# Local-attention stage: gates in ScalarE's banks, values queued behind the gelus, query and key products directly behind the scores

## The chip, the cores and the metric

One core of one Trainium2 chip. A core has TensorE (PE; PEld is its weight load), VectorE (DVE), ScalarE (ACT), GpSimd (POOL) and SyncE (SP), which here only issues DMAs. The metric is the device time of the whole kernel in microseconds (us), the median over runs.

## The reference, cut to what matters

The kernel is a decoder of twelve blocks (attention, cross attention, feed-forward, four times), each followed by a layernorm. The change touches the sixth block alone, `L1_ffn`: six layers of windowed attention plus a gated feed-forward part, on 4 batches of 256 tokens of 128 features.

```python
def attn_layer(x, Wqkv, qs, ksc, Wo):          # x here is shift_tokens(x)
    q, k, v = split(x @ Wqkv)                  # 16 heads of 64
    q, k = l2norm(q) * qs, l2norm(k) * ksc
    q = q * cos * scale + rotate_half(q) * sin * scale
    k = k * cos / scale + rotate_half(k) * sin / scale
    return local_attention(q, k, v) @ Wo       # windows of 32 see 64 keys
def ffn_layer(x, g, bln, W1, b1, W2, b2):      # x here is shift_tokens(x)
    xn = layernorm(x) * g + bln
    a, gate = split(xn @ W1 + b1)              # 341 features each
    return a * gelu(gate) @ W2 + b2
# six times: x = x + attn_layer(...); x = x + ffn_layer(...)
```

## The kernel before

The stage is a software pipeline over 24 *units* (6 layers x 4 batches, `Unit`). Each engine walks its own written list, the plan, once for each body k from -2 to 25 (`l1_ffn_run`); bodies 2 to 21 are a hardware loop of 5 rounds with 4 bodies each. Body k holds the scores and weights of unit k and its attended values. A step of kind PROJECT belongs to unit k+1, one of kind FEED to unit k-1, and a prime (') moves a step to one unit earlier. So `p0` in body k is unit k+1's, `y1` unit k-1's, `gate01'` unit k-2's.

A unit has eight *items* c (pairs of heads), and a body eight *sections*, one to an item. The steps:

- TensorE: `B` puts the mask into the two score banks 0 and 1, `S` adds the scores (32 small matmuls); `T` transposes the weights p of one item and the attended values `att` of an earlier one into bank 4; `G` is only waits, `V` the values (32 small matmuls, banks 2 and 3); `p0` to `p7` are the query and key products (128 x 512, banks 6 and 7 in turn), `p8` to `p11` the value products (bank 5); `t0` to `t7` transpose normalised queries and keys (bank 5). The feed-forward part: `y1` (Wo, 16 matmuls), `mean`, `var`, `spread` (layernorm statistics), `gate` and `value` (the halves of W1, 3 chunks each), `y2` (W2).
- ScalarE: `X` exponentials, `c` copies bank 4 to `l1fb_both`, `q` squares a product, `e` copies a transposed query or key, `v` a value product, `gelu`.
- VectorE: `max` of the scores, `inv` reciprocal of the sums (L3409), `att` (L3414), `r` the rotation of a product (L3391, L3394 twice), its sum of squares (L3396) and a floor on it, the *clamp* (L3398), and the small steps `x1`, `centre`, `vareps`, `diag`, `xn`, `g`, `x2`, `tab` (tables of a new layer), `xs` (shifted input of unit k+2).
- GpSimd: `n`, three instructions for each product: add, power, multiply (L3340, L3342, L3344), and `root` (L3349) once a unit.

A step starts when its predecessors' semaphores allow (`after`) and everything ahead of it on its own engine has been issued. Bank reuse is guarded the same way: `p_u` waits for `rot_(u-2)`, `B_c` for `X_(c-1)`, `G_c` for `c_c` and `att_(c-1)`. The plans of before:

```python
PE_PLAN = """G6' B0 V6' S0 t4' gate01' T7' gate2'    G7' B1 V7' S1 t5' T0 p0 value01' p1    G0 B2 V0 S2 t6' T1 p2 y2' p8    G1 B3 V1 S3 t7' T2 p3 y1 p9
             G2 B4 V2 S4 t0 T3 p4 mean p10       G3 B5 V3 S5 t1 T4 p5 var p11          G4 B6 V4 S6 t2 T5 p6          G5 B7 V5 S7 t3 T6 p7 spread""".split()
DVE_PLAN = """inv6' att6' max0 r7' tab    inv7' att7' max1 g2' r0 g0' g1'    inv0 att0 max2 r1 x2'    inv1 att1 max3 r2 x1
              inv2 att2 max4 r3 centre    inv3 att3 max5 r4 vareps           inv4 att4 max6 r5 diag xs    inv5 att5 max7 r6 xn""".split()
ACT_PLAN = """e4' X0 c7' gelu0' gelu1' gelu2'    e5' X1 c0 q0 q1    e6' X2 c1 q2 v8    e7' X3 c2 q3 v9
              e0 X4 c3 q4 v10    e1 X5 c4 q5 v11    e2 X6 c5 q6    e3 X7 c6 q7""".split()
POOL_PLAN = """n6'    n7'    n0    n1    n2    n3 root    n4    n5""".split()
```

Of the kernel before, what the change touches and what calls it, by code (L numbers as in the profile page):

```python
# [3172 lines left out]
PROJ_BANK = lambda u: 6 + u % 2  # L3173

# [4 lines left out]


PE_PLAN = """G6' B0 V6' S0 t4' gate01' T7' gate2'    G7' B1 V7' S1 t5' T0 p0 value01' p1    G0 B2 V0 S2 t6' T1 p2 y2' p8    G1 B3 V1 S3 t7' T2 p3 y1 p9
             G2 B4 V2 S4 t0 T3 p4 mean p10       G3 B5 V3 S5 t1 T4 p5 var p11          G4 B6 V4 S6 t2 T5 p6          G5 B7 V5 S7 t3 T6 p7 spread""".split()
DVE_PLAN = """inv6' att6' max0 r7' tab    inv7' att7' max1 g2' r0 g0' g1'    inv0 att0 max2 r1 x2'    inv1 att1 max3 r2 x1
              inv2 att2 max4 r3 centre    inv3 att3 max5 r4 vareps           inv4 att4 max6 r5 diag xs    inv5 att5 max7 r6 xn""".split()
ACT_PLAN = """e4' X0 c7' gelu0' gelu1' gelu2'    e5' X1 c0 q0 q1    e6' X2 c1 q2 v8    e7' X3 c2 q3 v9
              e0 X4 c3 q4 v10    e1 X5 c4 q5 v11    e2 X6 c5 q6    e3 X7 c6 q7""".split()
POOL_PLAN = """n6'    n7'    n0    n1    n2    n3 root    n4    n5""".split()


def l1_ffn_layers(nc, chip, f):  # L3190

# [625 lines left out]
```

## Time and profile before

| | us |
|---|---|
| median of 3 runs | 2754.36 (2754.32 to 2757.46) |
| the profiled execution: its time | 2755.87 |
| its span, first to last instruction | 2753.8 |
| the local-attention stage in it | 749 to 1957 |
| PE / PEld / DVE / ACT / POOL busy, whole span | 2283 / 1363 / 1519 / 1098 / 923 |

The stage repeats: the order of the matmuls and their distances are nearly the same in every body, so one body can be read for all. Below, an *interval* is the distance from the start of one group to the start of the next on the same engine, which is what a step takes of an engine; the durations in the rows include a pipelined end and are some hundredths longer.

### The profile page before, as it was taken

To read this page: it belongs to the slowest core of one execution; us is meant where nothing else is said; L and a number is where in the kernel's file an instruction comes from. 1 tells how busy PE (TensorE), PEld (TensorE's weight loads), DVE (VectorE), ACT (ScalarE), POOL (GpSimd) and SP (SyncE) were. 2 spreads that over 40 slices of the span, in tenths; PEclk is the share of its full clock that TensorE was granted. 3 is DMA by queue.
4 is the path that set the end of the run, shared out by engine and by line. 5 is a ranking of instruction groups with operands and counts; after the bars stand their busy time and mean duration, and the time that the engine had idled before them with its cause. 6 is when DMAs were issued, how large, how long until landed. Compare 5 with 4: busy or idle time off the path is not lost. (4 is left out here: it accounts for less than half of the span.)

```text
span 2753.8 us, 62410 instructions
## 1 busy us (share of the span) xinstructions
PE 2283.4 (83%) x24591; PEld 1362.7 (49%) x24643; DVE 1519.4 (55%) x3524; ACT 1097.8 (40%) x2452; POOL 923.2 (34%) x807
## 2 busy tenths in 40 slices
PE   4979998699578888787887878878598897898998
PEld 2446666354435555555554555545355444454443
DVE  3544544474487766767676676765364223473333
ACT  1324451254155545555555555554152011164221
POOL 2010000101296766666666666664100002000000
PEclk8989999898789999999998999998797798698999
DMA  1100000000110112012011011100000110100010
GB/s 58 26 27 1 1 1 1 16 3 2 43 36 23 45 31 49 20 31 53 15 45 39 23 38 39 36 24 16 8 10 1 31 30 0 24 2 25 23 35 19
DMA packets 57697, 65.37 MB, mean 24 GB/s; under 512 B 8957, under 2 KB 37285, under 8 KB 57396
## 3 DMA queue, kind: packets, MB, share of 16 engines
q1 hardware_dynamic: 54900, 58.86, 8.3%
q8 instruction: 206, 3.38, 0.5%
q10 hardware_dynamic: 2496, 2.36, 0.3%
q14 instruction: 95, 0.78, 0.1%
HBM read 33.26 MB, written 0.52 MB: 12 GB/s over the span
## 5 line engine op out<-in xcount | busy, mean ns | idle before, releaser
L3340 POOL TENSOR_TENSOR l1fb_qk<-l1fb_qk,l1fb_r 128x512 f32<-128x512 f32 x192 | 249.4, 1299 | 302.2 <-DVE l1fb_r L3394 300.7
L3342 POOL TENSOR_TENSOR l1fb_rinv<-l1fb_ssq,neghalf 128x8 f32<-128x8 f32 x192 | 317.5, 1653 | 14.2
L3530 PE MATMUL ps<-l1fb_wqkv,l1fb_xs 128*128 128x512 f32 x384 | 223.3, 668 | 4.8 <-DMA l1fb_wqkv<-in_L_ffn_Wqkv 4.2
L3344 POOL TENSOR_TENSOR l1fb_qk<-l1fb_qk,l1fb_rinv 128x512 f32<-128x512 f32 x192 | 200.4, 1044 | 15.1
L3493 ACT ACTIVATE l1fb_p<-ps,l1fb_shift 128x64 f32<-128x64 f32 x768 | 177.7, 320 | 44.7 <-DVE l1fb_shift L3404 44.4
L3581 PE MATMUL ps<-l1f_band,ident_b 128*128 128x128 bf16 x384 | 56.7, 232 | 158.9 <-DVE l1fb_g L3453 96.8
L3391 DVE TENSOR_TENSOR l1fb_qk<-ps,l1fb_turn_tab 128x512 f32<-128x512 f32 x192 | 131.1, 683 | 78.3 <-ACT l1fb_sq L3473 78.3
L3581 PEld LDWEIGHTS ps<-l1f_band,ident_b 128*128 128x128 bf16 x384 | 24.1, 99 | 291.8 <-issue 239.6
L3562 PE MATMUL ps<-ident,l1fb_qk 128*128 128x128 f32 x768 | 138.8, 308 | 9.2 <-POOL l1fb_qk L3344 8.4
L3394 DVE TENSOR_TENSOR l1fb_r<-ps,l1fb_turn_tab 128x256 f32<-128x256 f32 x384 | 143.3, 415 | 0.0
L3479 ACT ACTIVATE l1fb_kT<-ps 128x512 f32<-128x512 f32 x96 | 57.4, 598 | 209.4 <-PE ps L3562 209.4
L3473 ACT ACTIVATE l1fb_sq<-ps 128x512 f32<-128x512 f32 x192 | 116.6, 623 | 47.3 <-PE ps L3530 43.6
L3398 DVE TENSOR_TENSOR l1fb_ssq<-l1fb_ssq,l1fb_tiny 128x8 f32<-128x8 f32 x192 | 131.2, 683 | 6.6
L3396 DVE TENSOR_REDUCE l1fb_ssq<-l1fb_sq 128x8 f32<-128x512 f32 x192 | 129.8, 676 | 0.0
L3612 PE MATMUL ps<-ident,l1fb_p 128*128 128x128 f32 x384 | 88.4, 315 | 46.8 <-DVE l1fb_att L3414 38.0
L3588 PE MATMUL ps<-l1fb_kT,l1fb_qT 64*32 64x64 f32 x6144 | 118.6, 236 | 7.4 <-issue 7.3
L3501 ACT ACTIVATE l1fb_both<-ps 128x512 f32<-128x512 f32 (+1 forms) x193 | 119.0, 617 | 9.6 <-PE ps L3612 9.6
L3409 DVE RECIPROCAL l1fb_rden<-ps 128x4 f32<-128x4 f32 x192 | 35.0, 183 | 148.5 <-PE ps L3597 136.7
L475 DVE TENSOR_REDUCE l3x_nm<-ps 128x1 f32<-128x512 f32 x128 | 82.7, 686 | 58.4 <-PE ps L356 58.2
L3479 ACT ACTIVATE l1fb_qT<-ps 128x512 f32<-128x512 f32 x96 | 57.3, 596 | 142.2 <-PE ps L3562 142.2
L3485 ACT ACTIVATE l1fb_v<-ps 128x512 f32<-128x512 f32 x96 | 57.4, 598 | 137.4 <-PE ps L3545 137.0
L2828 DVE TENSOR_TENSOR l3f_mid<-ps,l3f_act 128x512 f32<-128x512 f32 x64 | 44.2, 691 | 118.1 <-PE ps L2988 78.2
(712 smaller groups left out, 5358.9 us busy)
## 6 DMA issues: line engine op xcount, KB each, us to landing
l1fb_v<-l1fb_v SPq DMA_DIRECT2D x48, 260.0 KB, 4.4
l1fb_v<-l1fb_v SPq DMA_DIRECT2D x48, 195.0 KB, 3.8
l1fb_wqkv<-in_L_ffn_Wqkv SPq DMA_DIRECT2D x24, 256.0 KB, 2.7
l3f_w<-in_L_ffn_W SPq DMA_DIRECT2D x21, 256.0 KB, 3.4
l2f_w<-in_L_ffn_W SPq DMA_DIRECT2D x16, 256.0 KB, 3.1
l1fb_wqkv<-in_L_ffn_Wqkv SPq DMA_DIRECT2D x6, 512.0 KB, 6.6
l1fb_wo<-in_L_ffn_Wo SPq DMA_DIRECT2D x6, 512.0 KB, 4.0
l1fb_w<-in_L_ffn_W SPq DMA_DIRECT2D x6, 341.0 KB, 3.2
```

What stands on the lines that cost most here:

```text
L3340: nc.gpsimd.tensor_tensor(w.qk[:, u, :], w.qk[:, u, :], w.r2[:, u % 2, :], ALU.add).then_inc(*w.unit_norm.end(f"add{u}"))
L3342: nc.gpsimd.tensor_tensor(w.rinv[:, u, :], w.ssq[:, u, :], chip.neghalf[:, 0:8], ALU.pow).then_inc(*w.unit_norm.end(f"rinv{u}"))
L3344: nc.gpsimd.tensor_tensor(heads(w.qk[:, u, :]), heads(w.qk[:, u, :]), w.rinv[:, u, :].unsqueeze(2).to_broadcast([P, 8, FFN_DH]), ALU.mult) ...
L3391: nc.vector.tensor_tensor(r1, src, tab(0, slice(0, DH)), ALU.mult)
L3394: last = nc.vector.tensor_tensor(r2[:, :, o], src[:, :, other], tab(1, o), ALU.mult)
L3396: nc.vector.tensor_reduce(w.ssq[:, u, :], heads(w.sq[:, u % 2, :]), AX.X, ALU.add).then_inc(*w.rot.end(f"ssq{u}"))
L3398: nc.vector.tensor_tensor(w.ssq[:, u, :], w.ssq[:, u, :], fp(w.tiny), ALU.max).then_inc(*w.rot.end(f"clamp{u}"))
L3493: last = nc.scalar.activation(w.p[:, c % 2, q, j, :], ps[:, SCORE_BANK + j, q * SEEN:(q + 1) * SEEN], ACT.Exp, bias=w.shift[:, c, j, q:q + 1])
L3501: nc.scalar.activation(w.both[:, ITEMS * x.odd + c, parts, :], ps[:, ITEM_BANK, :].rearrange("p (k t) -> p k t", k=2)[:, parts, :], ACT.Copy)\
L3530: nc.tensor.matmul(ps[:, PROJ_BANK(u), :], w.xs[:, x.odd, q * P:(q + 1) * P], w.wqkv[:, col:col + 512], start=True, stop=True)\
L3562: last = nc.tensor.transpose(ps[:, TURN_BANK, c * S + q * P:c * S + (q + 1) * P], w.qk[:, even + q, at:at + P], chip.ident[:, :])
L3588: last = nc.tensor.matmul(ps[at:at + EDGE, SCORE_BANK + j, q * SEEN:(q + 1) * SEEN], w.qT[rows, x.odd, c, EDGE * n:EDGE * (n + 1)], w.kT[r ...
```

## The change

All four plans are rewritten, the order of the items stays. The attended values are transposed two items later instead of one (`BEHIND`). The feed-forward products move to the unused right halves of banks 2 and 3 (`FED`), except the three gates, which go to banks 4 and 5, whose readers are on ScalarE; the values of the gate are computed behind the gelus. `p_c` stands directly behind `S_c`, and VectorE rotates `r_(c-1)` in section c instead of `r_c`. Inside `r` the sum of squares and the clamp come first, the clamp is a `tensor_scalar` with a constant instead of a `tensor_tensor` with a tile of constants, and GpSimd takes the power before the add. The two token shifts (`xs` and `x1s`) and the square of the centred input move from VectorE to ScalarE (`xs`, `shift`, `dsq`).

```diff
+FED = {"y1": (3, 1), "mean": (3, 1), "var": (2, 1), "spread": (2, 1), "gate0": (4, 0), "gate1": (5, 0), "gate2": (5, 1),
+       "value0": (2, 1), "value1": (3, 1), "value2": (2, 1), "y2": (2, 1)}      # (bank, half)
+BEHIND = 2
+PE_PLAN = """B0 S0 p0 T7' G6' t4' V6' t5' spread'    B1 S1 p1 G7' T0 V7' gate'    B2 S2 p2 G0 T1 V0 t6' p8 value0'    B3 S3 p3 T2 G1 t7' V1 p9 value2'
+             B4 S4 p4 T3 G2 t0 V2 y1    B5 S5 p5 T4 G3 t1 V3 y2' mean    B6 S6 p6 T5 G4 t2 V4 p10 var    B7 S7 p7 T6 G5 t3 V5 p11""".split()
+DVE_PLAN = """max0 inv6' att6' r7' tab    xn' max1 inv7' att7' r0    max2 inv0 att0 r1    g0' g1' max3 inv1 att1 r2
+              g2' max4 inv2 att2 r3    x1 max5 inv3 att3 r4    x2' centre max6 inv4 att4 r5    vareps max7 inv5 att5 r6 diag""".split()
+ACT_PLAN = """X0 e4' c7' q0 e5'    X1 c0 q1 gelu0' gelu1' gelu2'    X2 c1 q2 e6' v8    X3 c2 e7' q3 v9
+              X4 c3 e0 q4    X5 shift c4 e1 q5    X6 dsq c5 e2 q6 v10    X7 c6 e3 q7 v11 xs""".split()
+POOL_PLAN = """n7'    n0    n1    n2    n3    n4    n5    root n6""".split()
...
     def unit_norm(x, u):                                  # GpSimd
+        after(eng, w.rot, f"clamp{u}", x)
+        nc.gpsimd.tensor_tensor(w.rinv[:, u, :], w.ssq[:, u, :], chip.neghalf[:, 0:8], ALU.pow)...
         after(eng, w.rot, f"rot{u}", x)
         nc.gpsimd.tensor_tensor(w.qk[:, u, :], w.qk[:, u, :], w.r2[:, u % 2, :], ALU.add)...
-        after(eng, w.rot, f"clamp{u}", x)
-        nc.gpsimd.tensor_tensor(w.rinv[:, u, :], w.ssq[:, u, :], chip.neghalf[:, 0:8], ALU.pow)...
...
     def rotate(x, u):                                     # VectorE
         after(eng, w.sqs, f"sq{u}", x)
+        nc.vector.tensor_reduce(w.ssq[:, u, :], heads(w.sq[:, u % 2, :]), AX.X, ALU.add)...
+        after(eng, w.rot, f"ssq{u}", x)
+        nc.vector.tensor_scalar(w.ssq[:, u, :], w.ssq[:, u, :], 1e-24, None, ALU.max)...
...                                                        # then the three products, as before
-        nc.vector.tensor_reduce(w.ssq[:, u, :], heads(w.sq[:, u % 2, :]), AX.X, ALU.add)...
-        after(eng, w.rot, f"ssq{u}", x)
-        nc.vector.tensor_tensor(w.ssq[:, u, :], w.ssq[:, u, :], fp(w.tiny), ALU.max)...
...
+    def moved_on(dst, src):                               # ScalarE: xs (next_input) and x1s (residual_moved)
+        nc.scalar.activation(dst[0:DH, :], src[0:DH, :], ACT.Copy)
+        return nc.scalar.activation(dst[DH:P, 1:S], src[DH:P, 0:S - 1], ACT.Copy)
...
     def odd_window(x, u):                                 # TensorE: p8 to p11 follow the copies of bank 5
-        elif m >= 2:
-            after(eng, w.turned, f"e{m - 2}", x)
+            after(eng, w.turned, f"e{6 + m}", x.past(1))  # p8: e6', p9: e7'
+        else:
+            after(eng, w.turned, f"e{m}", x)              # p10: e2, p11: e3
...
     def weights_turned(x, c):                             # TensorE: T
-        after(eng, w.att_made, f"att{(c - 1) % ITEMS}", before)
+        after(eng, w.att_made, f"att{(c - BEHIND) % ITEMS}", before)
+        if c == 1:
+            after(eng, w.gelu, "gelu0", x.past(2))        # bank 4 held gate0
...
     def attended(x):                                      # TensorE: y1
-        after(eng, w.att_made, "att1", x.past(-1))
-        after(eng, w.norm, "x2", x.past(1))
+        after(eng, w.att_made, "att2", now)               # VectorE reads banks 2 and 3
...
+    def gates(x):
+        after(eng, w.made, "xn", x)
+        after(eng, w.turned, "e5", now)
+        chunk("gate", 1)
+        chunk("gate", 2)
+        eng.wait_ge(*w.kept.done("c0", now.t))            # bank 4
+        chunk("gate", 0).then_inc(*w.feed.end("gate"))
     def chunk_values(x, which):
+        after(eng, w.gelu, f"gelu{which or 1}", x)
+        after(eng, w.att_made, "att1" if which else "att0", now)
+        if which:
+            after(eng, w.made, "g1", x)
     def out(x):                                           # y2
-        after(eng, w.att_made, "att0", x.past(-2))
+        after(eng, w.made, "g2", x)
+        after(eng, w.att_made, "att3", x.past(-2))
```

## Rows read from the trace of the kernel before

**Rows 1.** Timeline of POOL, the root of four units: start us, us, idle before.

```profile
943.95 0.70 POOL L3349 TENSOR_TENSOR l1fb_rstd<-l1fb_rstd,neghalf 128x2 f32<-128x2 f32 x1 [1.68 <-DVE l1fb_rstd L3435]
...
1039.76 0.70 POOL L3349 TENSOR_TENSOR l1fb_rstd<-l1fb_rstd,neghalf 128x2 f32<-128x2 f32 x1 [1.65 <-DVE l1fb_rstd L3435]
1093.54 0.70 POOL L3349 TENSOR_TENSOR l1fb_rstd<-l1fb_rstd,neghalf 128x2 f32<-128x2 f32 x1 [1.68 <-DVE l1fb_rstd L3435]
1141.80 0.70 POOL L3349 TENSOR_TENSOR l1fb_rstd<-l1fb_rstd,neghalf 128x2 f32<-128x2 f32 x1 [1.68 <-DVE l1fb_rstd L3435]
```

**Rows 2.** Windows, one body: busy of PE, PEld, DVE, ACT, POOL, granted clock, DMA.

```profile
1302.36:1350.58 48.22, 39.24 (x666) 25.40 (x667) 34.98 (x86) 25.52 (x65) 32.52 (x26) 0.93 0.10 23
```

**Rows 3.** Timeline of PE: B2 after a wait, then section 3 (B, V, S, t, T, p, y1, p9).

```profile
1315.92 0.39 PE L3581 MATMUL ps<-l1f_band,ident_b 128*128 128x128 bf16 x2 [4.09 <-DVE l1fb_g L3453]
...
1323.33 0.28 PE L3581 MATMUL ps<-l1f_band,ident_b 128*128 128x128 bf16 x2
1323.55 0.46 PE L3597 MATMUL ps<-l1fb_v,l1fb_both 64*32 64x65 f32 x32
1323.81 0.59 PE L3588 MATMUL ps<-l1fb_kT,l1fb_qT 64*32 64x64 f32 x32
1324.34 0.66 PE L3562 MATMUL ps<-ident,l1fb_qk 128*128 128x128 f32 x4
1324.90 0.44 PE L3612 MATMUL ps<-ident,l1fb_p 128*128 128x128 f32 x2
...
1325.39 1.02 PE L3530 MATMUL ps<-l1fb_wqkv,l1fb_xs 128*128 128x512 f32 x2
1326.25 3.62 PE L3621 MATMUL ps<-l1fb_both,l1fb_wo 128*128 128x256 f32 x16
1329.80 1.08 PE L3545 MATMUL ps<-l1fb_wqkv,l1fb_xs 128*64 128x512 f32 x4
```

**Rows 4.** Timeline of DVE in the same section; the last row is two sections on.

```profile
1324.13 0.18 DVE L3409 RECIPROCAL l1fb_rden<-ps 128x4 f32<-128x4 f32 x1 [1.22 <-PE ps L3597]
1324.42 0.42 DVE L3414 TENSOR_TENSOR l1fb_att<-ps,l1fb_rden 128x256 f32<-128x256 f32 x1
...
1325.09 0.68 DVE L3391 TENSOR_TENSOR l1fb_qk<-ps,l1fb_turn_tab 128x512 f32<-128x512 f32 x1
1325.69 0.75 DVE L3394 TENSOR_TENSOR l1fb_r<-ps,l1fb_turn_tab 128x256 f32<-128x256 f32 x2
1326.35 0.68 DVE L3396 TENSOR_REDUCE l1fb_ssq<-l1fb_sq 128x8 f32<-128x512 f32 x1
1327.06 0.75 DVE L3398 TENSOR_TENSOR l1fb_ssq<-l1fb_ssq,l1fb_tiny 128x8 f32<-128x8 f32 x1
...
1339.47 0.17 DVE L3398 TENSOR_TENSOR l1fb_ssq<-l1fb_ssq,l1fb_tiny 128x8 f32<-128x8 f32 x1
```

**Rows 5.** Timeline of POOL: the add beside the clamp of 1327.06.

```profile
1326.51 1.27 POOL L3340 TENSOR_TENSOR l1fb_qk<-l1fb_qk,l1fb_r 128x512 f32<-128x512 f32 x1 [2.95 <-DVE l1fb_r L3394]
```

**Rows 6.** Timeline of ACT around the gelus.

```profile
1305.97 1.28 ACT L3508 ACT_TABLE_LOAD   x1
1307.27 1.19 ACT L3508 ACTIVATE l1fb_g<-ps,l1fb_col 128x256 f32<-128x256 f32 x3
...
1308.96 1.28 ACT L3493 ACT_TABLE_LOAD   x1
1310.26 0.93 ACT L3493 ACTIVATE l1fb_p<-ps,l1fb_shift 128x64 f32<-128x64 f32 x4
1311.06 0.61 ACT L3501 ACTIVATE l1fb_both<-ps 128x512 f32<-128x512 f32 x1
```

**Rows 7.** Timeline of PE: T6 and p7 in a body at a loop's end.

```profile
1245.45 0.44 PE L3612 MATMUL ps<-ident,l1fb_p 128*128 128x128 f32 x2 [2.04 <-DVE l1fb_att L3414]
...
1245.95 1.92 PE L3530 MATMUL ps<-l1fb_wqkv,l1fb_xs 128*128 128x512 f32 x2
```

**Rows 8.** Timeline of PE: T6 and p7 in a body within a round.

```profile
1347.21 0.44 PE L3612 MATMUL ps<-ident,l1fb_p 128*128 128x128 f32 x2 [1.72 <-DVE l1fb_att L3414]
...
1347.71 1.02 PE L3530 MATMUL ps<-l1fb_wqkv,l1fb_xs 128*128 128x512 f32 x2
```

More of the change, by code:

```diff
@@ L3173, with fed @@
 PROJ_BANK = lambda u: 6 + u % 2
[L3181 to L3187, printed above, removed]
+FED = {"y1": (3, 1), "mean": (3, 1), "var": (2, 1), "spread": (2, 1), "gate0": (4, 0), "gate1": (5, 0), "gate2": (5, 1),
[8 more added lines that the diff above has]
+POOL_PLAN = """n7'    n0    n1    n2    n3    n4    n5    root n6""".split()
+def fed(chip, name, n=P):
+    bank, half = FED[name]
+    return chip.ps[0:n, bank, half * S:(half + 1) * S]
 def l1_ffn_layers(nc, chip, f):
@@ L3386, in rotate @@
         after(eng, w.sqs, f"sq{u}", x)
+        nc.vector.tensor_reduce(w.ssq[:, u, :], heads(w.sq[:, u % 2, :]), AX.X, ALU.add).then_inc(*w.rot.end(f"ssq{u}"))
+        after(eng, w.rot, f"ssq{u}", x)
+        nc.vector.tensor_scalar(w.ssq[:, u, :], w.ssq[:, u, :], 1e-24, None, ALU.max).then_inc(*w.rot.end(f"clamp{u}"))
         after(eng, w.turn, f"t{u // 2 * 2 + 1}", x.past(1))
@@ L3411, in attended @@
     def attended(x, c):
[L3412 removed]
+        after(eng, w.T, f"T{c}", x)
         after(eng, w.inv, f"inv{c}", x)
@@ L3630, in variance @@
     def variance(x):
-        after(eng, w.norm, "dsq", x)
-        after(eng, w.att_made, "att3", x.past(-1))
+        after(eng, w.moved, "dsq", x)
+        after(eng, w.att_made, "att4", x.past(-1))
+        after(eng, w.made, "x2", x.past(1))
         for q in range(QT):
-            last = nc.tensor.matmul(ps[:, VALUE_BANK, q:q + 1], w.dsq[:, q, :], f.mean_w[:, 0:1], start=True, stop=True)
-        last.then_inc(*w.feed.end("var"))
+            last = nc.tensor.matmul(fed(chip, "var")[:, q:q + 1], w.dsq[:, q, :], f.mean_w[:, 0:1], start=True, stop=True)
@@ L3637, in spread @@
+        last.then_inc(*w.mixed.end("var"))
     def spread(x):
         after(eng, w.norm, "diag", x)
[L3639 to L3657 removed]
@@ L3659, in chunk_values @@
-    def chunk_values(x, which):
-        after(eng, w.att_made, "att7", x.past(-1))
-        for i in (0, 1):
-            at, n = FFN_CHUNKS[i]
-            last = nc.tensor.matmul(ps[0:n, VALUE_BANK + i, 0:S], w.w1[:, at:at + n], fp(w.diff), start=True, stop=True)
-        last.then_inc(*w.feed.end("value01"))
+        after(eng, w.att_made, "att6", x.past(-1))
+        nc.tensor.matmul(fed(chip, "spread"), chip.ones[:, 0:P], w.g[:, 2, :], start=True, stop=True).then_inc(*w.feed.end("spread"))
```

186 lines of the change are left out of this document (93 added, 93 removed).

## The prediction

> **What bounds the kernel now.** I read the timeline of GpSimd first, because the root comes once in each unit and so clocks the stage. The reader is to see two distances [rows 1]: 53.8 us for the body in which the loop goes round, some 48.1 for a plain one, and 197.85 for a round of four (1141.80 - 943.95). So the turn of the loop costs 5.7. The windows of one body come next [rows 2]: in 48.2 us PE is busy 39.2, DVE 35.0, POOL 32.5, ACT 25.5, at a granted clock of 0.93. No engine is full. The clock says that 0.07 of 48.2, doubled, 6.7 us, ran at half speed (1.2 instead of 2.4 GHz). What the unit loses is seen on PE: B2 waits 4.09 us for DVE's `g` [rows 3], T6 waits 1.72 for `att` [rows 8], and smaller waits follow. At full speed the PE work of a body is 8 x (B .22, V .26, S .53, t .56, T .49, p .86 = 2.92) = 23.4, four value products of 1.01 (1.08 with its tail) = 4.0, y1 3.55 (so .22 for a matmul of 256 columns), and gates, values, y2, mean, var and spread, 24 such matmuls and a little, 5.6 [rows 3]: 36.6 us. Some 11.5 us of a body are waits and low clock. That is all there is to win.
>
> **What the change removes.** The wait of 4.09 goes as it stands: `g0' g1'` were queued on DVE behind `r0`, and that behind squares which ScalarE made after a table load, the gelus and another load. DVE gets shorter: the clamp took 0.75 beside an add on POOL (1327.06 + .75 = 1327.81, the add ends 1327.78 [rows 4, 5]) and 0.17 with POOL idle [rows 4]; shifts and square leave for ACT. But DVE is not the bound, so its busy time counts only where it lies in a chain.
>
> **What it adds: a chain through every section.** In section c DVE now does max, `inv_(c-2) att_(c-2) r_(c-1)`, and `p_(c+1)`, third on PE in the next section, waits for `rot_(c-1)`. `V_(c-2)` is at the end of section c. From the start of V: 0.58 to the reciprocal (1324.13 - 1323.55), 0.29 to att, 0.34 to the sum of squares (att's duration less the usual overlap), 0.71 to the clamp, 0.10 over it, 0.60 to the second product, 0.75 to its end, and 0.05 to PE: 3.42 [rows 3, 4], with p's own .86, T .49 and, where t stands ahead of V, .56. So V to V is at least 5.33, and 4.77 without t. Before, p had a section and more of slack. Behind p are queued T, G, t, V and with them the next att and max; nothing overtakes.
>
> **The body, V to V**, with that floor and what PE or ACT add:
>
> - V6' to V7' and V7' to V0: 4.77 each. The gates (6 matmuls, 1.3) lie within the chain's 3.42.
> - V0 to V1: t6' ends .82 after V0 starts. p8 then waits for `e6'`, because both use bank 5. ScalarE: from V6', DVE is free of `r7'` after 3.3, then xn (.44 + .34, two steps like att), max1 .45 to X1: V6' + 4.5, that is V0 - 5.0. Then X1 .80, c0 .48, q1 .62, load 1.30, gelus 1.19, load 1.30, X2 .80, c1 .48, q2 .50, e6' .60, .1 to PE [rows 6]: V0 + 3.2. PE idles 2.35. Then p8 1.01, value0' .87, B, S, p, T, t 2.66: 7.7.
> - V1 to V2: 5.33. e7' ahead of p9 costs .5, but p4 would wait anyway.
> - V2 to V3: y1 writes a bank that att2 reads, so it waits until 1.34 after V2 (.58 + .29 + .42 + .05), then 3.55 and 2.66: 7.55.
> - V3 to V4: 1.34, y2' 1.3, mean .5, 2.66: 5.8.
> - V4 to V5 and V5 to V6': 5.33 each. The waits of p10, p11 and t5' for their `e` (.5 to .9 each) lie inside the chain.
>
> Sum: 4.77 x 2 + 7.7 + 5.33 x 3 + 7.55 + 5.8 = 46.6. What hides the rest: POOL needs 32.5 / 8 = 4.1 for a product [rows 2] and is idle when the next clamp comes, at least 4.77 later; that is the cover of the clamp's 0.17. ACT carries six more copies (.38 each by the slope between 64 columns, .23 an instruction in X, and 512 columns, .61) outside the chain. The window copies by DMA now start after v11 in section 7, 12 us ahead of G0; the queue also holds the 512 KB of value weights once a layer. I count all of it at nothing; if POOL's cover went, the clamp is back at .75, and if the copies were late, G0 waits and all behind it.
>
> **Two costs without a direct row.** Hops after a wait (weights loaded while PE stands): 0 by T6 after its wait [rows 8], 0.1 in each of five waits as an upper bound; I take .3 a unit. The clock: it held after a wait of 1.72 [rows 8] and p7 took 1.02; it fell after 2.04 [rows 7] and p7 took 1.92. Before p8 PE stands 2.35. A fall costs p8 and value0' at half speed, 1.9; none costs 0. As short waits lie apart and only this one is above 2.04, I take .9, as if every second body fell. Unit: 46.6 + .3 + .9 = 47.8.
>
> **The loop's turn and the ends.** Turning cost 5.7. The new chain has slack of its own where engines restart (p0 waits .9 anyway), so I take 4 (0 to 6). `tab`, once a round, now stands ahead of xn' and max1 and delays the ScalarE chain by its 1.0. A round: 4 x 47.8 + 4 + 1.0 = 196.2, against 197.85: -1.65, over five rounds -8. Two plain bodies outside the loop give -.6. The last unit queues values behind gelus (+1.5) but has no products to wait for (-2 to -3). Ends: -1. Sum -10. The profiled run took 2755.9, its span is 2753.8, the median of the runs 2754.4; from the median, **2745**.
>
> **A page that speaks against.** The Trainium skill (SBUF — State Buffer, Who interferes with whom) says that a `tensor_scalar` in a 2-port mode also locks the port that VectorE and GpSimd share, so the new form of the clamp would be no protection by itself. The rows agree that the clamp waits out a GpSimd add. By the page it is the order alone that spares the wait. With that order the sum above stays; without it every chain step is .58 longer, which is the second rival.
>
> **Rivals.**
>
> 1. *The clock holds and the hops are free.* Unit 46.6, 1.2 below my value over 22 bodies: -26, **2719**. For it: nothing but p8's wait exceeds 1.72. Against: 2.35 is above the 2.04 that made it fall.
> 2. *The chain V, att, r, p is longer than the rows say, above all by a clamp that still waits* (slower). Place: DVE between sum of squares and rotation. Five of eight steps have no other slack, so .1 costs 22 x 5 x .1 = 11; from +.14 on the kernel is slower than now. A clamp of .75 gives +63: **2808**. For it: POOL is busy in most of a unit. Against: clamps come 4.8 to 7.7 apart and POOL needs 4.1.
> 3. *The clock falls in every body before p8*, and for some steps more than p8 and value0'. +1.0 over 22 bodies: **2767**. For it: [rows 7]. Against: a body's waits are otherwise more even than now.
> 4. *The 4.09 is gained and nothing is given back*: the products are not bound by r. Then the body would near PE's 36.6 plus 2 or 3 of waits, some 40, time 2575. I can't find the slack; small.
>
> **How the numbers follow.** A measurement of this kernel can tell about 0.2%, 5.5 us. Forecast (2730 to 2762) .40; rival 1 (2700 to 2730) .20; rival 3 (2756 to 2785) .22; rival 2 (2775 to 2830) .12; rival 4 and things unseen .06, half on each side. Faster: .20 + .03 + more than half of the forecast's, .23 = .46. Same: .12 of the forecast's and .02 of rival 3 = .14. Slower: the rest, .40. The range leaves out half of rival 1's lower part, most of rival 2 and rival 4: 2708 to 2795. The forecast's own range is 2730 to 2762.
>
> **What would show it.** Right: the distance between roots near 47.8; B2 without a wait; PE idle before p8 (L3545) of 2 to 2.5 for ScalarE's copy; waits of .4 to .9 before p on DVE's rotation in five sections; y1 and y2 waiting near 1.1 for att; clamps of .17. Wrong: clamps of .7 (rival 2), a low clock in each body behind p8 (rival 3), roots below 47 (rival 1), p without a wait (rival 4).

## The result, and the profile after

The changed kernel takes 2787.5 us (median of 4 runs, 2783.8 to 2794.9) against 2754.3 for the kernel before (median of 4, 2752.5 to 2757.5): ratio 1.0123, 95% interval 1.0099 to 1.0146. It is 1.2% slower. The forecast was 2745; the range 2708 to 2795 holds the value, the direction is wrong. The profiled execution took 2794.9 us, its span is 2793.0, which is 39.2 more than the span of before. It is the slowest of the four; the medians differ by 33.2, so some 6 of the 39 are spread between executions.

The first lines of the page of the changed kernel: busy time of each engine, its share of the span, instructions.

```profile
PE 2302.6 (82%) x24591; PEld 1342.1 (48%) x24643; DVE 1391.8 (50%) x3403; ACT 1144.2 (41%) x2573; POOL 911.5 (33%) x807
```

VectorE has lost 128 us of work and the kernel is slower: it was not the bound. Windows, four bodies of the changed kernel, each from B0 to B0 (columns as in [rows 2]); the first ends with the loop's turn, the third is the one in which a new layer's tables are made, the last is a plain one.

```profile
1018.39:1070.32 51.93, 39.77 (x668) 24.20 (x667) 30.46 (x80) 28.74 (x73) 34.55 (x27) 0.97 0.14 34
1070.32:1118.99 48.67, 39.57 (x666) 24.36 (x667) 27.11 (x70) 26.11 (x67) 29.57 (x24) 0.97 0.13 34
1118.99:1169.46 50.47, 40.21 (x668) 25.10 (x667) 30.63 (x81) 27.43 (x70) 32.16 (x25) 0.93 0.15 36
1169.46:1219.81 50.35, 40.96 (x668) 24.74 (x667) 28.71 (x75) 27.53 (x70) 32.06 (x25) 0.93 0.13 31
```

This round is 201.4 us, and the mean of the five is 200.9, where 196.2 was forecast and 197.85 was read from the kernel before (the mean of its five is 197.1). A *plain* body, one without a turn, not behind a turn and without new tables, is 50.35, forecast 47.8. Where its time goes is read on PE between V0 and V1 (timeline of PE, changed kernel; it answers to [rows 3]):

```profile
1182.90 0.46 PE L3617 MATMUL ps<-l1fb_v,l1fb_both 64*32 64x65 f32 x32
1183.29 0.66 PE L3575 MATMUL ps<-ident,l1fb_qk 128*128 128x128 f32 x4
1186.74 1.98 PE L3554 MATMUL ps<-l1fb_wqkv,l1fb_xs 128*64 128x512 f32 x4 [2.79 <-ACT l1fb_kT L3474]
1188.65 2.08 PE L3671 MATMUL ps<-l1fb_diff,l1fb_w 128*128 128x256 f32 x4
1190.52 0.42 PE L3601 MATMUL ps<-l1f_band,ident_b 128*128 128x128 bf16 x2
1190.87 0.68 PE L3608 MATMUL ps<-l1fb_kT,l1fb_qT 64*32 64x64 f32 x32
1191.48 1.86 PE L3539 MATMUL ps<-l1fb_wqkv,l1fb_xs 128*128 128x512 f32 x2
...
1194.14 0.46 PE L3617 MATMUL ps<-l1fb_v,l1fb_both 64*32 64x65 f32 x32
```

p8 waits 2.79 us for ScalarE's `e6'`, and then p8, value0', B3, S3 and p3 run at half speed (p8 1.98 against 1.08): from the start of p8 to V1 7.40 us, where the same work took 4.54 in the forecast's rows. Why `e6'` is late is read backwards on ScalarE and VectorE. Timeline of ACT, changed kernel:

```profile
1178.57 0.93 ACT L3488 ACTIVATE l1fb_p<-ps,l1fb_shift 128x64 f32<-128x64 f32 x4 [3.40 <-DVE l1fb_shift L3404]
...
1180.50 1.28 ACT L3502 ACT_TABLE_LOAD   x1
1181.79 1.19 ACT L3502 ACTIVATE l1fb_g<-ps,l1fb_col 128x256 f32<-128x256 f32 x3
1183.00 1.28 ACT L3488 ACT_TABLE_LOAD   x1
1184.30 0.93 ACT L3488 ACTIVATE l1fb_p<-ps,l1fb_shift 128x64 f32<-128x64 f32 x4
...
1186.06 0.63 ACT L3474 ACTIVATE l1fb_kT<-ps 128x512 f32<-128x512 f32 x1
```

ScalarE stands 3.40 us for max1. Timeline of DVE ahead of it, with the tables of another body behind the "..." and what they delay:

```profile
1176.29 0.41 DVE L3439 TENSOR_TENSOR l1fb_diff<-l1fb_diff,ps 128x256 f32<-128x256 f32 x1
1176.74 1.47 DVE L3441 TENSOR_SCALAR l1fb_diff<-l1fb_diff,l1fb_col 128x256 f32<-128x256 f32 x1
1178.13 0.41 DVE L3404 TENSOR_REDUCE l1fb_shift<-ps 128x4 f32<-128x256 f32 x1
...
1126.07 2.95 DVE L3378 TENSOR_TENSOR l1fb_turn_tab<-l1f_xpos,l1f_spread 128x128 f32<-128x128 f32 x6 [0.17 <-DVE l1fb_r L3397]
1129.25 0.42 DVE L3439 TENSOR_TENSOR l1fb_diff<-l1fb_diff,ps 128x256 f32<-128x256 f32 x1 [0.23 <-DVE l1fb_turn_tab L3378]
1129.70 0.41 DVE L3441 TENSOR_SCALAR l1fb_diff<-l1fb_diff,l1fb_col 128x256 f32<-128x256 f32 x1
```

And GpSimd at the same time (timeline of POOL):

```profile
1176.79 1.27 POOL L3350 TENSOR_TENSOR l1fb_qk<-l1fb_qk,l1fb_r 128x512 f32<-128x512 f32 x1
```

xn is a `tensor_scalar` from SBUF to SBUF. With GpSimd not adding it took .41 (1129.70); beside the add, which ends at 1178.06, it took 1.47 and ended .15 behind it. In the loop it is so in every body but a layer's first: whatever its own start, xn ends .14 to .16 behind the add. That is the rule of the Trainium skill (SBUF — State Buffer, Who interferes with whom) that the prediction held against the clamp: the trace agrees with it, only not at the place to which I had applied it. The tables, six small products, took 2.95 where they took 1.05 before. The clamp itself, the thing that I had watched, has a mean of 185 ns over 192 times; only five took more than .2, all of them in the first 35 us of the stage or behind body 22.

T0, which waits for xn's first step behind the tables, and the gates behind it (timeline of PE):

```profile
1129.72 0.69 PE L3637 MATMUL ps<-ident,l1fb_p 128*128 128x128 f32 x2 [2.63 <-DVE l1fb_diff L3439]
```

The chain of waits, summed (PE of the changed kernel: line waited for, us in total, times, longest):

```profile
PE ps L3554 <- ACT l1fb_kT L3474: 84.9, 93, 2.8
PE ps L3539 <- DVE l1fb_r L3397: 68.7, 99, 2.4
PE ps L3646 <- DVE l1fb_att L3414: 20.8, 23, 1.0
PE ps L3699 <- DVE l1fb_att L3414: 19.9, 22, 1.0
```

The stages of the 39 us: up to the body with k = 0 (781.62 against 775.28) +6.3, that body +1.9, bodies 1 and 22 +6.3, the twenty of the loop 1004.7 against 985.4, +19.3, and the tail behind the last B0 (the start of body 23) +5.4.

### The profile page after: what moved, and what is told of

Its sections match the earlier page's. It is cut to its first block and busy times, and to the rows that moved or that the text cites. A ratio compares the mean times of both kernels' runs of the same rounds, so it can differ in the third digit from the quotient of the medians.

```text
span 2793.0 us, 62203 instructions
## 1 busy us (share of the span) xinstructions
PE 2302.6 (82%) x24591; PEld 1342.1 (48%) x24643; DVE 1391.8 (50%) x3403; ACT 1144.2 (41%) x2573; POOL 911.5 (33%) x807
## 5 line engine op out<-in xcount | busy, mean ns | idle before, releaser
L3539 PE MATMUL ps<-l1fb_wqkv,l1fb_xs 128*128 128x512 f32 x384 | 227.6, 676 | 74.8 <-DVE l1fb_r L3397 68.7
L3350 POOL TENSOR_TENSOR l1fb_qk<-l1fb_qk,l1fb_r 128x512 f32<-128x512 f32 x192 | 243.6, 1269 | 0.0
L3554 PE MATMUL ps<-l1fb_wqkv,l1fb_xs 128*64 128x512 f32 x384 | 115.0, 680 | 85.0 <-ACT l1fb_kT L3474 84.9
L3575 PE MATMUL ps<-ident,l1fb_qk 128*128 128x128 f32 x768 | 122.2, 282 | 13.4 <-ACT l1fb_qT L3474 8.2
L3671 PE MATMUL ps<-l1fb_diff,l1fb_w 128*128 128x256 f32 (+1 forms) x288 | 108.3, 501 | 15.0 <-ACT l1fb_both L3496 9.2
L3637 PEld LDWEIGHTS ps<-ident,l1fb_p 128*128 128x128 f32 x384 | 53.8, 146 | 121.8 <-issue 89.0
L3539 PEld LDWEIGHTS ps<-l1fb_wqkv,l1fb_xs 128*128 128x128 f32 x384 | 60.4, 197 | 106.4 <-DVE l1fb_r L3397 72.3
L447 ACT ACTIVATE l1a_e<-ps 128x512 f32<-128x512 f32 x128 | 69.6, 594 | 95.3 <-PE ps L368 95.2
L3646 PE MATMUL ps<-l1fb_both,l1fb_wo 128*128 128x256 f32 x384 | 90.7, 390 | 20.8 <-DVE l1fb_att L3414 20.8
L475 DVE TENSOR_REDUCE l1a_nm<-ps 128x2 f32<-128x512 f32 x128 | 82.6, 687 | 46.1 <-PE ps L356 45.9
L2930 ACT ACTIVATE l3f_act<-ps 128x512 f32<-128x512 f32 x64 | 38.2, 597 | 158.0 <-PE ps L2983 158.0
```

The source lines that it names most:

```text
L475: nc.vector.tensor_reduce(dst, src, AX.X, ALU.max, negate=True).then_inc(*h.maxed.one())
L3539: nc.tensor.matmul(ps[:, PROJ_BANK(u), :], w.xs[:, x.odd, q * P:(q + 1) * P], w.wqkv[:, col:col + 512], start=True, stop=True)\
L3575: last = nc.tensor.transpose(ps[:, TURN_BANK, c * S + q * P:c * S + (q + 1) * P], w.qk[:, even + q, at:at + P], chip.ident[:, :])
```

## The experiments

Twelve kernels, each timed in turn with the kernel before. All are the changed kernel with small edits, most of them in the written orders. Where a plain body is given beside the time of the run, mind that the other bodies of a round gain less, so that the run gains less than 22 times the plain body's gain.

**Keys ahead of the weights.** ScalarE makes `e6'`, for which p8 waits, ahead of X2.

```diff
-ACT_PLAN: ... gelu0' gelu1' gelu2'    X2 c1 q2 e6' v8 ...
+ACT_PLAN: ... gelu0' gelu1' gelu2'    e6' X2 c1 q2 v8 ...
```

> One step of ScalarE's plan moves: e6' stands ahead of X2 instead of behind q2, so that p8, which needs e6', does not wait for the second table load, X2, c1 and q2. Theory A (the one long wait before p8 costs itself and a fallen clock behind it): PE's idle before p8 falls from 2.8 to under 1, the clock holds, the way from V0 to V1 falls from 11.2 to about 6.6, the body from 50.4 to some 46, the kernel to 2680 to 2700. Theory B (the low clock comes from the sum of small waits, not from this one): only the wait itself is won, 1.7 a body, and the kernel stays near 2750. Theory C (something else in the section is late anyway, so that the idle only moves, say to B3 behind the later X2): no change, 2780 to 2790.

2737.3 us (2734.6 to 2739.7), ratio 0.9941 [0.9924, 0.9957]. Timeline of PE and windows of a plain body and of one with the loop's turn:

```profile
1171.53 1.08 PE L3554 MATMUL ps<-l1fb_wqkv,l1fb_xs 128*64 128x512 f32 x4 [0.69 <-ACT l1fb_kT L3474]
...
1156.36:1201.97 45.61, 38.22 (x668) 23.52 (x667) 28.70 (x75) 27.38 (x70) 32.05 (x25) 1.00 0.14 34
1010.79:1059.54 48.75, 38.28 (x668) 23.51 (x667) 30.53 (x80) 28.68 (x73) 34.86 (x27) 1.00 0.15 37
```

The wait falls from 2.79 to .69, and the body by 4.74: 2.1 of wait and the rest clock, which is now 1.00. With the clock quiet the turn can be read too: 48.75 - 45.61 = 3.1, and 1.6 more in the body behind it (47.20; 46.74 to 48.59 over the four turns, 1.8 in the mean); and a layer's first body takes 48.9 to 49.7, 3.3 to 4.1 more than a plain one. 50 us from the place of one 0.6 us copy. The plain body is what the first theory said, the run is not (2737 for 2680 to 2700): it was worked out as if every body lost the clock, and in the changed kernel only 11 of the 20 of the loop do, seven of them for half the price (below). The loop gains 2.7 a body, not 4.7.

**Rotation ahead of the attended values** on VectorE.

```diff
-DVE_PLAN: ... max2 inv0 att0 r1    g0' g1' max3 inv1 att1 r2 ...
+DVE_PLAN: ... max2 r1 inv0 att0    g0' g1' max3 r2 inv1 att1 ...
```

> VectorE's plan alone changes: in each section r stands right behind max instead of behind inv and att, so that p no longer hangs on the values of the section before. Theory A (the chain V, att, r, p binds five steps of the body): PE's waits before p on the rotation, 2.5 a body, vanish, and the body falls by 1.5 to 2.5, the kernel to 2735 to 2755; what is left is PE's wait before p8 with its low clock. Theory B (the chain is only one of several equal ones: inv and att are now late, and with them y1, y2 and T): the waits move to y1, y2 and T, body and kernel as they were, 2775 to 2800.

2701.1 us (2692.1 to 2704.6), ratio 0.9797 [0.9772, 0.9821]. Of the 68.7 us of p's waits on the rotation 4.6 are left, and 14.3 of new ones stand for ScalarE's `xs`; plain bodies take 44.52, although p8 still waits 2.6. That is better than the first theory (2735 to 2755), and the edit does more than the theory says: in its loop xn meets no add and takes .41 every time, so the gain is not the chain's alone. In this kernel the clock came through p8's wait in all bodies from 1142 on:

```profile
1157.66 1.08 PE L3554 MATMUL ps<-l1fb_wqkv,l1fb_xs 128*64 128x512 f32 x4 [2.58 <-ACT l1fb_kT L3474]
```

before 1142 bodies of the same kind took up to 47.20 with p8 at 1.98 behind 2.61.

**Products behind the values** on TensorE, the placing in the title undone by three steps.

```diff
-PE_PLAN: B2 S2 p2 G0 T1 V0 t6' p8 value0'    B3 S3 p3 T2 G1 t7' V1 p9 value2' ...
+PE_PLAN: B2 S2 G0 T1 V0 t6' p2 p8 value0'    B3 S3 T2 G1 t7' V1 p3 p9 value2' ...
```

> TensorE's plan alone changes: each p_c goes from behind S_c to behind V_(c-2), which undoes the placement of the products that the change's name speaks of, and keeps all else of it. Theory A: p then has most of a section of slack (its waits on the rotation, 2.5 a body, go) and covers .86 of each of the waits that follow V (t5', p8, p9, y1, y2, p10, p11, together some 3.3 besides p8); the wait before p8 falls below 2, the clock may hold. Body 43 to 47, kernel 2640 to 2710. Theory B (ScalarE's order binds: its q_c comes later now and holds back e_c behind it): the e copies get late, body 48 to 51, kernel 2740 to 2800.

2682.4 us (2678.7 to 2685.9), ratio 0.9743 [0.9725, 0.9760]: 105 below the changed kernel, the most of any single edit, and the time within what the first theory said. p's wait on the rotation leaves the list of waits, and p2 now fills .9 of p8's. A plain body is 42.80 with the clock held and 44.0 to 44.5 without. The same wait before p8 has both outcomes (timeline of PE):

```profile
955.24 1.08 PE L3554 MATMUL ps<-l1fb_wqkv,l1fb_xs 128*64 128x512 f32 x4 [1.93 <-ACT l1fb_kT L3474]
...
998.04 1.67 PE L3554 MATMUL ps<-l1fb_wqkv,l1fb_xs 128*64 128x512 f32 x4 [1.93 <-ACT l1fb_kT L3474]
```

**xn's scale on ScalarE**, ahead of X1, so that it can't meet GpSimd on VectorE.

```diff
-        nc.vector.tensor_scalar(fp(w.diff), fp(w.diff), w.col[:, 0:1], w.col[:, 1:2], ALU.mult, ALU.add)
+        nc.scalar.activation(fp(w.diff), fp(w.diff), ACT.Identity, bias=w.col[:, 1:2], scale=w.col[:, 0:1])
```

> The layernorm's scale and bias (xn) goes from a tensor_scalar on VectorE, which took 1.47 us beside an add on GpSimd, to ScalarE, ahead of X1, where it can't meet GpSimd. Nothing else moves. Theory A (the wait for GpSimd is passed on through max1, X1 and the gelus to e6' and p8): X1 starts 1.2 to 1.4 earlier, PE's idle before p8 falls from 2.8 to 1.4 to 1.6, and as it is then below 2.0 the clock holds: body 46 to 47.5, kernel 2690 to 2720. Theory B (the clock falls whatever this wait is): 1.3 a body, kernel 2755 to 2765. Theory C (X1 is bound elsewhere): no change, 2780 to 2790.

2741.1 us (2738.4 to 2752.4), ratio 0.9957 [0.9944, 0.9970]. p8 waits 1.56 at the full clock, and a plain body is 46.15:

```profile
1174.05 1.08 PE L3557 MATMUL ps<-l1fb_wqkv,l1fb_xs 128*64 128x512 f32 x4 [1.56 <-ACT l1fb_kT L3473]
```

The 1.06 us that one instruction waited for GpSimd cost 4.2 in a plain body, 1.3 of it wait and 2.9 clock, 2.3 a body over the loop, and 46 in all. The body is what the first theory said, the run again is not (2741 for 2690 to 2720).

**value0' ahead of p8**, so that it is computed in the wait.

```diff
-PE_PLAN: ... t6' p8 value0' ...
+PE_PLAN: ... t6' value0' p8 ...
```

> One edit on TensorE's plan of the changed kernel: value0' stands ahead of p8 instead of behind it, so that its four matmuls lie in the time in which p8 waits for ScalarE's copy. In the changed kernel V0 starts at 1182.90, the gelus are done when it starts, and att0 ends 1.3 us after it, so value0' can run from about V0 + 1.34 to V0 + 2.2, and what is left as a wait before p8 (2.79 us at 1186.74) is about 1.9 us, with a wait of .5 before value0'. Theory A (the clock is what the kernel lost: from the start of p8 to V1 7.40 us instead of 4.54): the granted clock holds over the two short waits, as it did over 1.56 us in the run with the scale on ScalarE, p8 takes 1.08 instead of 1.98, and a plain body of 50.35 us comes to 50.35 - .87 (value0' now in the wait) - 2.86 = 46.6; the run near 2787 - 50 to - 80. Theory B (the clock isn't the cause, the chain to p8 is simply too long): only .87 a body is won, body 49.5, run near 2768. Theory C (the clock falls all the same, since 1.9 us is still a long stop): as B, with p8 at 1.98.

2751.5 us (2749.4 to 2761.7), ratio 0.9993 [0.9983, 1.0004]. Between the theories: plain bodies are 46.5 with the clock held and 48.0 where it fell. Of the ten bodies with this wait, the plain ones and those with a turn, it fell in six, behind a wait of only 1.35.

```profile
1174.18 1.13 PE L3671 MATMUL ps<-l1fb_diff,l1fb_w 128*128 128x256 f32 x4 [0.31 <-DVE l1fb_att L3414]
1176.66 1.84 PE L3554 MATMUL ps<-l1fb_wqkv,l1fb_xs 128*64 128x512 f32 x4 [1.35 <-ACT l1fb_kT L3474]
1178.43 0.39 PE L3601 MATMUL ps<-l1f_band,ident_b 128*128 128x128 bf16 x2
```

**The clamp in its old form**, at its new place.

```diff
-        nc.vector.tensor_scalar(w.ssq[:, u, :], w.ssq[:, u, :], 1e-24, None, ALU.max)
+        nc.vector.tensor_tensor(w.ssq[:, u, :], w.ssq[:, u, :], fp(w.tiny), ALU.max)
```

> One edit on VectorE: the clamp is again a tensor_tensor with a tile of constants, in the new place (ahead of the rotation, GpSimd's add behind the power). Theory A (it is the order alone that spares the clamp its wait, since GpSimd is idle when it comes): its median stays .17 us, some single ones near 1.1 as now, and the run is within 6 us of 2787.5. Theory B (the form spares it: a tensor_scalar doesn't wait for GpSimd, a tensor_tensor does): median .7, .5 more in each of five steps of a body, 2787 + 50 to + 63 = 2840 to 2850. Against B speaks that xn, also a tensor_scalar, took 1.47 us beside GpSimd's add.

2793.3 us (2784.8 to 2796.3), ratio 1.0137 [1.0115, 1.0158], the changed kernel's within the spread. Groups of DVE, this kernel (busy, mean ns):

```profile
L3390 DVE TENSOR_TENSOR l1fb_ssq<-l1fb_ssq,l1fb_tiny 128x8 f32<-128x8 f32 x192 | 34.7, 181 | 6.6
```

181 ns in the old form, 185 in the new. The five clamps that an add or a multiply of GpSimd lengthens, at the stage's start and behind body 22, took 1.09, .28, .95, .48 and .81 in the new form and 1.08, .28, .94, .46 and .81 in the old: the form is worth nothing, and what spares the other clamps the wait is the order. In the kernel before, the same `tensor_tensor` had a median of .74.

**A filler before p8**: work is added, nothing moved. The expectation's 1.3 us was too low: each chunk is two matmuls for the profile, and the filler took 2.6.

```diff
+    def pad(x):                                            # PE_PLAN: ... t6' pad' p8 value0' ...
+        after(eng, w.att_made, "att0", x.past(-2))
+        for _ in range(6):
+            chunk("value", 0)                              # overwritten by value0'
```

> The changed kernel with work added and nothing moved: between t6' and p8 TensorE computes six matmuls of 256 columns whose result nobody reads (the first value chunk, into the place that value0' overwrites; they wait for att0, as value0' does). They need 6 x .22 = 1.3 us inside the 2.79 us in which p8 waits for ScalarE's copy, so the copy and the start of p8 stay where they are, and the wait before p8 comes to about .95, with one of .5 before the filler. Theory A (low clock behind the wait costs 2.9 us a body): the clock holds, p8 takes 1.08 instead of 1.98, from the start of p8 to V1 4.54 instead of 7.40, a plain body 50.35 - 2.9 = 47.5, the run 2787.5 - 2.9 x 20 = near 2730: more work, less time. If the clock falls late and for a shorter time, as with value0' ahead of p8 (wait of 1.35, p8 at 1.84, back up during p4), half of it, 2755. Theory B (clock isn't the cause): within 6 us of 2787.5 or slower by what the filler delays.

2783.2 us (2779.8 to 2785.9), ratio 1.0099 [1.0083, 1.0116]. Timeline of PE:

```profile
1187.39 2.86 PE L3671 MATMUL ps<-l1fb_diff,l1fb_w 128*128 128x256 f32 x12 [0.31 <-DVE l1fb_att L3414]
1190.18 1.08 PE L3554 MATMUL ps<-l1fb_wqkv,l1fb_xs 128*64 128x512 f32 x4
1191.19 1.13 PE L3671 MATMUL ps<-l1fb_diff,l1fb_w 128*128 128x256 f32 x4
```

In a plain body p8 starts .30 later behind B0 than in the changed kernel (17.58 against 17.28), and yet the body is 47.74 instead of 50.35: -2.86 of clock, +.30 and a rounding. This is the clock's price by itself in such a body. The run does not show it: 4 us less than the changed kernel, with ranges that overlap, is what the second theory said, and the first had said 2730. The bodies say why: in all twenty of the loop p8 now takes 1.08, which gives back the 23 us that the clock took there, but the loop gains only 12 (992.6 against 1004.7), because the filler costs 11 where the clock had held anyway, and 6 outside it: behind a turn (49.41 for 48.67), in a layer's first body (51.12 for 50.47 and more) and in the first bodies of the stage (47.37 for 45.82). This round is 199.0 against 201.4.

**Three edits together**: products behind the values, `e6'` ahead of X2, scale on ScalarE.

> Three edits that were each tried alone, together: the products behind the values on TensorE (alone 2682.4), e6' ahead of X2 on ScalarE (alone 2737.3) and xn's scale on ScalarE (alone 2741.1), against 2787.5 with none. Theory A (what the second and third win alone is mostly the clock, 2.9 us a body, and the first kernel still loses it in most bodies: it has bodies of 42.80 and of 47.3 to 47.5 with the same wait of 1.93 before p8): the wait before p8 goes below .5, the clock holds in every plain body, a plain body takes 42 to 43, a round 185.0 - 3 x 4 = 173, the run near 2682 - 55 = 2627. Theory B (they all win the same slack, and the products alone have taken it): within 15 us of 2682. Sum of the three gains, if they were independent: 2787.5 - 105 - 50 - 46 = 2586, which would need a body below PE's 36.6 plus waits of 3 to 4.

2611.5 us (2606.3 to 2613.6), ratio 0.9477 [0.9461, 0.9492]. Plain bodies take 40.14 at a clock of 1.00; p8's wait there is .2 or less. That is faster than the first theory gave (2627); it had taken the bodies of 47.3 to 47.5 for plain ones with a low clock, and they are those with a turn, behind one or with new tables. The largest wait left is the layer's first T0:

```profile
PE ps L3640 <- DVE l1fb_diff L3440: 31.6, 18, 4.2
```

**And the tables late**: `tab` directly ahead of r0 instead of ahead of xn' and max1.

```diff
-DVE_PLAN: max0 inv6' att6' r7' tab    xn' max1 inv7' att7' r0 ...      # xn' here: its product xn0 alone
+DVE_PLAN: max0 inv6' att6' r7'    xn' max1 inv7' att7' tab r0 ...
```

> As the run with the three edits, and the layer's tables stand directly ahead of r0 on VectorE instead of ahead of xn' and max1. In the changed kernel their six products take 2.95 us at 1126.07 beside GpSimd's work, and T0 waits 2.63 us for xn' at 1129.72 (gates at the low clock, .6 more for a matmul pair and so on). Theory A (the tables delay the chain xn', gates, gelus, e6' once a layer and drop the clock there): 1 to 4 us a layer, 6 to 24 us faster than the three edits alone. Theory B (it only moves the delay to r0 and p2, which wait for VectorE anyway): within 6 us of it.

2586.7 us (2583.6 to 2589.9), ratio 0.9391 [0.9375, 0.9407]: the best version, 6.1% below the kernel before. The gain of 24.8 on the three edits alone is at the upper end of the first theory. Windows of four bodies, the first a plain one, the second with the turn at its end, the last a layer's first (its tables are made at 1233.59, in 1.51 us):

```profile
1098.61:1139.01 40.40, 38.27 (x669) 23.00 (x667) 27.30 (x74) 28.00 (x71) 32.08 (x26) 1.00 0.16 39
1139.01:1182.46 43.45, 38.11 (x668) 23.02 (x667) 28.46 (x77) 29.31 (x74) 35.31 (x28) 1.00 0.18 43
1182.46:1226.41 43.95, 40.41 (x667) 24.33 (x667) 26.89 (x71) 27.08 (x68) 28.82 (x24) 0.92 0.14 36
1226.41:1266.54 40.13, 38.04 (x668) 23.03 (x667) 28.80 (x80) 28.03 (x71) 32.02 (x26) 1.00 0.18 45
```

PE is busy 38.0 of 40.1 us. A layer's first body, 40.13, takes no longer than a plain one, 40.40, where it took 44.8 to 45.9 against 40.14 with the three edits alone; only the turn still costs 3.1 and, in the body behind it, 3.6 (with the clock at .92).

**p1 ahead of T0**, and then **p1 and p2 ahead**, in that version.

```diff
-PE_PLAN: B1 S1 G7' T0 V7' p1 gate'    B2 S2 G0 T1 V0 t6' p2 p8 value0' ...
+PE_PLAN: B1 S1 p1 G7' T0 V7' gate'    B2 S2 p2 G0 T1 V0 t6' p8 value0' ...     # the second; the first leaves p2
```

> As the run with three edits and late tables (2586.7), and p1 stands directly behind S1 again, ahead of T0, which there waits .86 us for xn0. p1's own rotation, r7', is on VectorE ahead of xn'. Theory A (the wait is a hole that p1's .96 fills): .8 a body where T0 waits, 16 to 19 bodies: 13 to 15 us faster, 2572. Theory B (T0's wait is the limit of a ring through VectorE and ScalarE, and shows up again at T1 or p8): within 6 us of 2586.7.

> As the last, and p2 also ahead of T1, which waits .76 us for gelu0. p2 needs the rotation of product 0, which VectorE makes behind att7: V7' + 3.4 us, while p2 would be issued at about V7' + 2.0 (gates 1.3, B .2, S .4). Theory A (p2 waits longer than T1 did and holds up T1, V0 and all behind): slower than the run with p1 alone by .6 a body, 13 us. Theory B (the wait of p2 only replaces that of T1): equal within 6 us, or faster by up to 5.

2590.2 (2585.5 to 2591.4), ratio 0.9399 [0.9383, 0.9415], no difference that these runs tell, as the second theory said; and 2622.9 (2619.4 to 2623.5), ratio 0.9517 [0.9501, 0.9533], 33 slower than with p1 alone, where 13 was expected. Timeline of PE, second kernel:

```profile
1332.15 1.13 PE L3542 MATMUL ps<-l1fb_wqkv,l1fb_xs 128*128 128x512 f32 x2 [0.52 <-DVE l1fb_r L3398]
1337.07 1.13 PE L3542 MATMUL ps<-l1fb_wqkv,l1fb_xs 128*128 128x512 f32 x2 [0.98 <-DVE l1fb_r L3398]
```

p2 ahead of its T is enough to bring the wait on the rotation back (42.8 us in 44 waits), and with it T1, V0 and the keys for p8 come later.

**The scale back on VectorE**, in the best version.

> The run with three edits and late tables (2586.7) without the scale on ScalarE: xn is again VectorE's tensor_scalar, .41 us alone and 1.47 beside GpSimd's add. Theory A (GpSimd's add still lies beside xn, xn' and max1 are later by 1.1, X1, the gelus and e6' with them, but the products' new place has left slack before p8): gates wait up to .7, T1 up to 1.5, bodies of 40.9 to 41.3 instead of 40.15 to 40.4, 15 to 25 us slower than 2586.7, with the clock held. Theory B (the wait before p8 or T1 exceeds 2 us again and the clock falls): 3 us or more a body, 2650. Theory C (all of it in slack): within 6 us.

2606.5 us (2601.7 to 2611.5), ratio 0.9456 [0.9441, 0.9472]: 20 slower, as the first theory said, plain bodies 41.04 with the clock held, T1 waiting up to 1.2 for the gelu. The wait for GpSimd now costs .8 a body over the loop instead of 2.3, and .6 in a plain one instead of 4.2, of which 2.9 had been clock.

## Why the prediction was wrong, point by point

In short: the waits named were there, and the sum failed on the sizes of its terms. xn's second step was put at .34 and took 1.47; the clock behind p8 was put at .9 and took 2.9 in a plain body; the tables were put at 1.0 and cost 3.0; the ends were put at -1 and cost +13.6; and the kernel before was read 10 us too long.

**What bounds the kernel** was right: no engine, but rings of waits. The distances were read too high, though: I took 197.85 for every round and 48.1 for the bodies 1 and 22, and the kernel before has 197.1 in the mean of the five rounds (the loop turns four times, not five) and 43.7 and 46.2. So the forecast counted 10 us that were never there to be replaced.

**The chain V, att, r, p** was right to .2 a step. The distances V to V of the plain body at 1169.46, from V6' on, are 4.92, 4.98, 11.24, 5.36, 7.42, 5.71, 5.36, 5.36, against 4.77, 4.77, 7.7, 5.33, 7.55, 5.8, 5.33, 5.33. Waits before p on the rotation are there in four sections, not five (.94, .88, .45, .28), y1 and y2 wait .9, B2 no longer waits. So the 4.09 was indeed gained and given back, and rival 4 shows in reverse what gave it back, for the most part: with p behind V, where p2 also fills a part of p8's wait, the same kernel is 105 faster.

**V0 to V1 is the step that failed** in a plain body, 11.24 for 7.7, and two terms of it.

- xn, ".44 + .34, two steps like att": the second took 1.47 beside GpSimd's add, and e6' and p8 came .64 later than forecast. I had asked what GpSimd does beside the clamp, which the new order keeps clear of it, and not beside xn, which the new order puts next to an add. In the loop it costs .55 a body net of the smaller steps, some 11 us.
- The clock term, "I take .9, as if every second body fell". I had priced a fall at p8 and value0' alone, 1.9; in a plain body it covers p8, value0', B, S and p3 and costs 2.9 (7.40 against 4.50 where it holds, and again -2.86 in the filler's body). Over the twenty bodies of the loop it cost 2.9 in four, 1.5 to 1.6 in seven and nothing in nine: 23 us, 1.15 a body. So over the loop a fall cost 2.1 for my 1.9 and came in 11 of 20 for my every second; the term was short by 5 us there, and by 2.0 in a plain body, where the clock fell every time. In a layer's first body it never fell at p8: rival 3, "in every body", came true in every body of the plain kind alone.

2.0 and .64 make the difference of 2.55 in a plain body; the other steps are off by up to .2 either way and nearly cancel with the .3 for hops.

**The tables**, "delays the ScalarE chain by its 1.0", took 2.95, with GpSimd's add and multiply beside them, and T0's wait of 2.63 drops the clock in the gates (their six matmuls take 2.93; 1.56 at the full clock, in the kernel with the rotation moved); it cost 3.3 to 4.1 a layer where the clock is otherwise quiet (the kernel with the keys first). In the changed kernel itself this hides: p8 then waits 1.4 to 1.7 in that body instead of 2.79 and the clock holds there, so that it is no longer than a plain one, 50.47 to 50.35. Against a plain body with the clock held (47.45) it is 3.0, not 1.0: 10 us over the loop.

**The loop's turn** was forecast at 4, five times, and comes four times. It measures 3.1 + 1.6 = 4.7 in the kernel with the keys first. In the changed kernel it often takes the place of a fall of the clock: behind three of the four turns the clock held, and the body took 48.6 to 48.7, 1.7 less than a plain one; behind the fourth it took 51.09.

**The waiting clamp** (rival 2) did not come true; the mean is .18 in both forms. Its price was paid by xn and the tables instead.

**The ends** were off by more than any other term: -1 forecast, 6.3 + 1.9 + 5.4 = +13.6 measured. I had counted what the last unit no longer waits for and not the first. Ahead of the first B0 PE stands 2.26 and 2.48 behind DVE and POOL in the chain of products (timeline of PE, changed kernel), because nothing of an earlier unit fills it; in body 0 p waits 2.35 and 2.09 for the rotation. With the rotation or the products moved body 0 takes 32.6 or 32.5 instead of 40.84, and the tail is 7 shorter: there it was this chain. Of the 6.3 ahead of the first B0 those two edits give back only 2.3 and 1.0; the rest stays unexplained.

```profile
768.80 1.12 PE L3539 MATMUL ps<-l1fb_wqkv,l1fb_xs 128*128 128x512 f32 x2 [2.26 <-DVE l1fb_r L3397]
...
772.40 1.12 PE L3575 MATMUL ps<-ident,l1fb_qk 128*128 128x128 f32 x4 [2.48 <-POOL l1fb_qk L3352]
```

Sum on the span: forecast -10, measured +39. Of the 49 between them, 15 are in the ends and 10 in the distances taken for the kernel before. The other 24 are the loop against my own sum, 1004.7 for 5 x 196.2 = 981: some 11 from xn, 10 from the tables, 5 from the clock, and 2 less for the turns. So the direction was lost on no single term, and the value fell within the range partly by luck.

The two kernels that take away xn's wait or the wait for the copy take 2741 and 2737, near my 2745. That is luck too: in the first the clock never falls behind p8 in the loop, which takes 959.5, not 981, and the 8 us that it is late at the first B0 are not in my sum either. What they do show is the margin: about 1 us of wait ahead of one matmul decides whether the clock falls behind it in half of the loop's bodies or in none.

What stays open is when exactly the clock falls. Waits of 1.35, of 1.93 and of 2.8 had both outcomes, each within one kernel. The traces show which bodies, not why.

## What to carry to other kernels

When an instruction is moved, read who works beside it at its new place, also for instructions that were cheap at the old one: a .41 us `tensor_scalar` became 1.47 beside GpSimd and, through a ring over three engines, 4.2 us in a plain body. When a change puts a wait of this size (1.35 to 2.8 here) on PE, work the sum out for both outcomes of the clock, with everything behind the wait at half speed until PE is back, 1.5 to 2.9 us here, and not for p8 alone; filling the wait with matmuls gave that back, but cost most of it again elsewhere, in bodies where the clock had held. And when a chain binds each step to the one before (V, att, r, p), look first for the order in which the product of the next step stands behind and not ahead of the link that is late: one such place was worth 105 us here, and three small edits on top another 96. And take the baseline of a forecast from all its rounds and from the bodies outside the loop, not from one round.

## What the runs showed of the hardware that I had not expected

- A `tensor_scalar` with two scalars from SBUF, 128x256 f32, takes .41 us alone and 1.47 beside a GpSimd add, and ends .14 to .16 behind it wherever the two overlap; a 128x8 one takes .17, and up to 1.09 beside an add or a multiply. In this it doesn't differ from a `tensor_tensor`: at the same five places the two forms are within .02 of each other.
- Added matmuls that nobody reads shorten a plain body by 2.6 us (50.35 to 47.74): with them p8 takes 1.08 instead of 1.98, at 2.4 GHz instead of 1.2. Over the whole run they gain nothing that can be told from noise.
- The granted clock fell behind a wait of 1.35 us in one kernel and held behind 2.58 in another; in the changed kernel itself it fell behind 2.79 in nine bodies and held behind 2.80 in one.
